# Moving one ScalarE pass over an fp8 weight chunk behind two softmax blocks, and giving GpSimd's weight scaling a second factor of 1.0

## The diff under test

ScalarE's pass over the first weight chunk, `weight_size(0)`, stands no longer between the two halves of the query copy but behind the exps of blocks 0 and 1, ahead of the copy of the values. GpSimd's `weight_scale` has two operations instead of one with nothing behind it: it multiplies by the reciprocal of the weight scale and then by 1.0. The results are the same.

```diff
@@ scalar engine
                 act.activation(q0[rows, h * HALF:(h + 1) * HALF], Q0P[h][rows, 0:HALF], ACT.Identity,
                                bias=bqs[rows, 0:1], scale=float(DH0) ** -0.5).then_inc(S["q0_first"], 1)
-                if h == 0:
-                    weight_size(0)
             probs(0)
             probs(1)
+            weight_size(0)
 
             act.wait_ge(S["zeroed"], 2)
             act.wait_ge(S["v0_mm"], 1)
@@ gpsimd
-                pool.tensor_scalar(ws[:, c, :], wf8[:, c, :], inv[:, 1:2], None, ALU.mult).then_inc(S["ws"], 1)
+                pool.tensor_scalar(ws[:, c, :], wf8[:, c, :], inv[:, 1:2], 1.0, ALU.mult, ALU.mult).then_inc(S["ws"], 1)
```

## The program it belongs to

```python
# g_* are gates; every core has x (128 x 512) and ctx (128 x 512) of its own
x = x + tanh(g_xattn[0]) * windowed_attention(layernorm(x), ctx)    # 4 windows, 8 heads of 8
x = x + tanh(g_ffn[0])   * fp8_linear(layernorm(x))
x = x + tanh(g_xattn[1]) * gqa_attention(layernorm(x), ctx)         # 32 heads of 16, 8 kv heads
x = x + tanh(g_ffn[1])   * routed_low_rank(layernorm(x))

def quantize_fp8(x, scale):                                        # in fp8_linear
    return jnp.clip(x / scale, -448, 448).astype(jnp.float8_e4m3fn)
a = quantize_fp8(x, input_scale) * input_scale
b = quantize_fp8(w, weight_scale) * weight_scale                    # w: 512 x 512
out = einsum('bsk,nk->bsn', a, b)
out = quantize_fp8(out, output_scale) * output_scale
```

## Where the time went without the edit

| | |
|---|---|
| measured time, median of 3 | 77.56 us |
| span of the profiled execution's slowest core | 76.2 us (the 8 cores: 73.7 to 76.2 us) |
| busy in the span: PE / DVE / ACT / POOL | 63.9 / 51.3 / 41.7 / 29.4 us |
| granted TensorE clock in 40 slices of 1.9 us, tenths | 9999999956999659999999999999999999999999 |
| chain that ended last, by engine | PE 40%, ACT 15%, DVE 15%, DMA 12%, POOL 7%, issue 5% |
| of that chain: the DMA of `wf`; ACT exps L452; POOL norm L830; POOL ws L847; ACT wa L475 | 12%; 9%; 4%; 3%; 3% |
| L847 POOL `ws`, 128x512 f32, x4 | mean 1674 ns |
| L830 POOL `norm`, 128x512 f32, x14 | mean 1038 ns |
| L851 POOL `wq8`, 128x512 bf16, x4 | mean 793 ns |
| L475 ACT `wa`, 128x512 f32, x4 | mean 744 ns |

### One profiled run, no edit

How to read it: one execution, slowest core, us unless ns; L and a number is a source line. 1 busy time by engine, 2 the same in 40 slices (tenths; PEclk the granted TensorE clock), 3 DMA queues, 4 the chain that set the end, 5 groups by cost and what they waited for, 6 DMA issues and landing times.

```text
span 76.2 us, 1350 instructions; the slowest of 8 cores (73.7 to 76.2 us)
## 1 busy us (share of the span) xinstructions
PE 63.9 (84%) x438; PEld 38.6 (51%) x438; DVE 51.3 (67%) x125; ACT 41.7 (55%) x171; POOL 29.4 (39%) x38
## 2 busy tenths in 40 slices
PE   5997895499993698999769699999799999998850
PEld 2334555366751454944247278778465454447420
DVE  0089885949999348899557993457889895063440
ACT  0610249999999690994409141099999911103300
POOL 6230049996579980504300010005877830002000
PEclk9999999956999659999999999999999999999999
DMA  0969999999893000000000000000000000000003
GB/s 4 274 49 148 191 405 421 350 156 128 308 371 132 0 4 0 0 0 0 0 0 9 0 0 0 0 0 0 0 0 0 13 0 0 0 0 0 0 0 138
DMA packets 2312, 5.91 MB, mean 78 GB/s; under 512 B 385, under 2 KB 897, under 8 KB 2050
## 3 DMA queue, kind: packets, MB, share of 16 engines
q1 hardware_dynamic: 2160, 5.82, 29.2%
q10 hardware_dynamic: 146, 0.02, 0.3%
HBM read 5.57 MB, written 0.26 MB: 77 GB/s over the span
## 4 chain that ended last, share of the span: by engine, by line
PE 40%; ACT 15%; DVE 15%; DMA 12%; POOL 7%; issue 5%; SPq 1%; DVEq 1%; ACTq 0%
DMA wf<-in_wf 12%; ACT prob L452 9%; PE SC L309 5%; PE PT L239 5%; PE SC L363 5%; PE SC L222 4%; POOL prob L830 4%; PE O L274 3%; PE O L293 3%; POOL ws L847 3%; ACT wa L475 3%; DVE nmax L623 3%; PE SC L197 2%; DVE probt L634 2%; PE A L274 1%
## 5 line engine op out<-in xcount | busy, mean ns | idle before, releaser
L452 ACT ACTIVATE prob<-SC,nmax 128x128 f32<-128x128 f32 x64 | 22.7, 419 | 2.8 <-DVE nmax L623 2.8
L830 POOL TENSOR_TENSOR prob<-prob,prec 128x512 f32<-128x512 f32 x14 | 14.4, 1038 | 10.0 <-DVE prec L628 10.0
L452 ACT ACTIVATION_READ_ACCUMULATOR prob<-SC,nmax 128x1 f32 x64 | 16.4, 260 | 0.0
L239 PE MATMUL PT<-w,prob 128*128 128x128 f32 x56 | 10.7, 327 | 2.6 <-POOL prob L830 2.4
L623 DVE TENSOR_REDUCE nmax<-SC 128x4 f32<-128x512 f32 x16 | 10.7, 678 | 3.2 <-PE SC L222 3.0
L239 PEld LDWEIGHTS PT<-w,prob 128*128 128x128 f32 x56 | 7.3, 163 | 6.8 <-POOL prob L830 4.8
L825 POOL TENSOR_TENSOR rs<-ve,halfm 128x1 f32<-128x1 f32 x4 | 2.4, 607 | 21.0 <-DVE ve L563 21.0
L847 POOL TENSOR_SCALAR ws<-wf,inv 128x512 f32<-128x512 f32 x4 | 6.7, 1674 | 5.1 <-DMA wf<-in_wf 5.1
L634 DVE COPY probt<-PT 128x512 f32<-128x512 f32 x11 | 7.4, 676 | 1.5 <-PE PT L239 1.4
L197 PE MATMUL SC<-warm_src 128*128 128x512 bf16 x20 | 6.7, 495 | 0.9 <-POOL warm_src L854 0.9
L222 PE MATMUL SC<-k,q 64*128 64x256 f32 x32 | 5.0, 432 | 2.2 <-ACT prob L452 1.9
(11 more groups left out here) (151 smaller groups left out, 106.4 us busy)
## 6 DMA issues: line engine op xcount, KB each, us to landing
wf<-in_wf SPq DMA_DIRECT2D x2, 512.0 KB, 9.4
wq<-in_wq SPq DMA_DIRECT2D x1, 1024.0 KB, 12.3
wo<-in_wo SPq DMA_DIRECT2D x1, 1024.0 KB, 15.4
wkv<-in_wkv SPq DMA_DIRECT2D x1, 512.0 KB, 10.6
wlow<-in_wlow SPq DMA_DIRECT2D x1, 272.0 KB, 15.5
x<-in_x SPq DMA_DIRECT2D x1, 256.0 KB, 2.9
ctxn<-in_ctxn SPq DMA_DIRECT2D x1, 256.0 KB, 9.2
ctxt<-in_ctxt SPq DMA_DIRECT2D x1, 256.0 KB, 9.2
```

The source lines that it names most:

```text
L239: last = pe.transpose(probt_bank(n, h), prob[:, n % P_BUFS, h, :], ident)
L452: last = act.activation(prob[:, n % P_BUFS, h, :], SC[n % S_BANKS][:, h * P:(h + 1) * P], ACT.Exp, bias=nmax[:, n, h:h + 1], accum_out=psu ...
L830: pool.tensor_tensor(at, at, prec[:, n, :].unsqueeze(2).to_broadcast([P, BH, P]), ALU.mult)\
```

## Measured

New time over old: 1.0174, so slower.

| | before | after |
|---|---|---|
| measured time, median of 6 | 77.68 us (76.97 to 77.96) | 78.61 us (77.64 to 78.86) |
| ratio, 95% interval | | 1.0174 (1.0088 to 1.0259) |
| span of the profiled execution's slowest core | 76.2 us | 75.8 us |
| busy POOL / PE / DVE / ACT in it | 29.4 / 63.9 / 51.3 / 41.7 us | 26.1 / 63.2 / 51.7 / 41.6 us |
| `ws` on POOL, mean of one | 1674 ns | 801 ns |

The plain ratio of the medians is 78.61 / 77.68 = 1.012. Three executions taken later gave 77.65 us against 77.05 us (1.008). The direction is the same each time; the size lies between 0.8 and 1.7%.

What follows compares the result with a forecast made beforehand. From the first weight landing to the first attention's end, ScalarE was taken as nearly saturated, GpSimd setting the pace near the end. 77.56 - 0.8 (scaling) - 0.4 (clock) + 0.2 (moved pass) = 76.6 us, range 75.4 to 77.8 us.

Steps and rivals of the forecast that it cites:

- The move gives the slowest core about nothing: ScalarE, first attention: exps start about 0.6 us earlier, the 0.72 us pass is paid behind them; summed as +0.2 us.
- The price on cores with early weights: ScalarE on cores like core 6 (weights at 10.03 us): moving the pass out of a partly filled gap costs some 0.5 us.
- A shorter idle of TensorE may spare one fall of the clock: TensorE's 1.97 us idle near block 5: shortening it is worth up to 1 us on some cores, counted as 0.4 us.
- The scaling falls to about 1.0 us, worth 0.8 us at the end: GpSimd's weight scaling: two operations take about 1.0 us a chunk instead of 1.56 us; 0.5 to 1.0 us gained, 0.8 counted.
- The strongest way to the other side: GpSimd's second operation costs another pass, each scaling 0.4 us longer; 78.3 us with the moved pass; slower by over 1%: 0.13.

## Review

### Why the prediction was wrong

The forecast was 76.6 us, faster, within 75.4 to 77.8 us; the kernel took 78.61 us against 77.68 us.

**Main cause.** The moved size pass made the kernel slower. It was moved out of a wait that ScalarE had anyway (2.2 us for TensorE's second query half) into a stretch where ScalarE works without a pause (2.00 of 2.00 us in every 2 us window from 12 to 20 us). With the move alone the kernel took 78.06 us against 77.29 us; with the faster scaling alone 76.96 us.

Two things make up the loss. One is the delay itself. Cores at the full clock took 73.8 us in the kernel before, 74.5 us with the move alone and 74.3 us with the whole change (medians over all executions that list their cores); cores at a clock of 0.965 to 0.979 took 74.9 us before and 75.6 us with the whole change. With the move alone no core was under 0.969, so that loss needed no core at a lower clock still.

The other is TensorE's clock. In 6 of 9 executions of the changed kernel the slowest core was at 0.951 to 0.953 and took 76.7 to 77.0 us; a core at 0.955 or less stood in 9 of 32 of the kernel before. With dummy matmuls in TensorE's waits no core was below 0.990, and the changed kernel took 76.48 us, the kernel before 76.24 us: 0.24 us is left of a difference of 0.93 us (0.60 us in later executions). How the loss splits between the two is not settled: by the dummy matmuls the greater part goes through the clock, but executions without a core at 0.955 or less also differ by 0.60 us (77.64 against 77.04 us in the median).

**"The move gives the slowest core about nothing."** This is the step that failed. It was worked out on a core whose weights landed at 10.5 us, where the pass cost the same wait wherever it stood. The price on cores with early weights was given as 0.5 us, near what it measured: on full-clock cores the copy of the values came 0.69 us later (14.37 against 13.68 us, of which some 0.06 us is a later start of that core) and the gelu 0.61 us later. But this price belonged in the sum for the slowest core. In the profile before, six of eight cores had their weights early enough to pay it, and the core with the latest weights (pass at 10.71 us) kept the full clock and took 74.4 us, not the longest. In the profiled changed kernel the copy of the values came at 14.05 to 14.45 us on all eight cores. Which core is slowest goes by the granted clock, and the delay comes on top of it: the slowest core took 76.7 to 77.0 us at a clock near 0.95 in six of nine executions, a full-clock core 74.3 us in the median.

**"A shorter idle of TensorE may spare one fall of the clock."** The term of 0.4 us for this was not gained. The idle time ahead of the transposes of block 5 did shrink, from 1.84 to 0.94 us on full-clock cores, and fewer cores were under a clock of 0.98: 34 of 72 against 166 of 256 (with the faster scaling alone 38 of 80). But the lowest clocks became more frequent, 9 of 72 cores at 0.951 to 0.953 against 13 of 256 at 0.927 to 0.955, and they set the time. Behind the moved pass TensorE waits longer: ahead of a block's value matmuls, near 17 us, 0.95 us instead of 0.42 us, and its busy time from 16 to 20 us fell from 2.88 to 2.27 us on full-clock cores. In the profiled execution all five cores at 0.977 were at 1.2 GHz from 20 to 22 us, where eight matmuls on the context took 1.92 us instead of 1.06 us on one of them and ScalarE stood idle 1.33 us for the transposes behind them; before, three of the four falling cores fell only towards 25 us, and the fourth, whose weights came late, there and from 14 to 18 us. The Trainium skill, "TensorE: Matmul & The Clock Gate", Part 1, says that the throttled state is the default and activity lifts it. The kernels with dummy matmuls agree: with TensorE busy 2.82 us from 16 to 20 us again, no core was under 0.990.

**"The scaling falls to about 1.0 us, worth 0.8 us at the end."** The operation was underrated and its worth overrated. A chunk took 0.69 us instead of 1.56 us, and 1.13 instead of 2.00 us for the last one. With the faster scaling alone the gain was 77.29 - 76.96 = 0.33 us, and the full-clock cores took 73.9 us against 73.8 us. The reason is a collision: with the scaling out of the way, VectorE's rounding step `wu` (two SBUF inputs) ran beside a GpSimd normalisation and took 1.53 us instead of 0.68 us, and the next block's reciprocals, behind it in program order, came 0.67 us later (0.1 us of it a later start of that core). The head start of 0.75 us that the scaling gave to one normalisation was gone at the next. The Trainium skill, "SBUF — State Buffer", section "SBUF: two separate sides", says of such a pair that one holds the shared port for its whole instruction while the other stands still. The trace agrees: the normalisation ran from 22.42 to 23.45 us, and `wu`, issued at 22.48 us, ended at 24.01 us, 0.56 us after it. Beside the one-operation scaling it does not hold: in the kernel before, `wu` ran from 22.36 us in 0.68 us while the scaling was under way from 21.20 to 23.20 us, and so on all eight cores. So the slow scaling had kept the normalisation out of the way of `wu` and cost it nothing itself.

**The strongest way to the other side** named a slower scaling as the cause of 78.3 us. The time was near, the cause was not: the scaling was never slower.

What stays open: why some cores of the changed kernel fall to 0.95 and not only to 0.977, since no profile holds such a core; how the loss splits between the delay and the clock; why the whole change costs 0.60 to 0.93 us, where the move alone (0.77 us) and the scaling alone (-0.33 us) add up to 0.44 us; and how the gain of 0.33 us from the faster scaling splits between the shorter TensorE wait and the rest.

### What to carry to other kernels

Before moving a pass, look at both ends: what its engine does in the place it leaves (an idle wait is free room) and whether it has any idle time behind the new place; if it has none, what the pass takes there (here 0.6 us) is added to everything after it. Where the slowest core sets the time, ask which cores are slowest and by what; here it was the granted clock, and a 0.6 us shift that spread TensorE's work thinner cost 0.60 to 0.93 us in the time. A faster operation on a shared port moves the next collision, so follow the gain for one block further before counting it.

### What the runs showed of the hardware that was not expected

- GpSimd's `tensor_scalar` on 128 x 512 float32 takes 1.56 us with one multiplication and 0.69 us with a second one by 1.0 behind it. The bf16 clip with two operations takes about the same, 1.36 us for two.
- Dummy matmuls in TensorE's waits make both kernels faster: the kernel before goes from 77.05 to 76.24 us, though its full-clock cores stay at 73.8 us. What they buy is that no core of the four executions was under 0.990; of the kernel before, in the 13 executions beside them, only 35 of 104 cores kept the full clock.
- VectorE's `wu`, with two SBUF inputs, takes 1.53 us when it is issued just behind a GpSimd `tensor_tensor`, and 0.68 us beside GpSimd's `tensor_scalar` with one operation.
